# Scan of a state-space layer: the norm's product ahead of the drive, the projection and its copy-out one step earlier

## The chip, the cores and the metric

One core of one Trainium2 chip. The metric is the device time of the whole kernel in microseconds (us), the median of 3 runs.

## The reference, cut to what matters

```python
def step(h, inp):                       # h: [B, 256, 16], L = 256 steps, B = 32
    dA_t, dB_t, x_t, C_t, t = inp
    h = h * dA_t + dB_t * x_t[:, :, None]
    nrm = jnp.sqrt(jnp.sum(h * h, axis=(1, 2), keepdims=True))
    fac = jnp.minimum(20.0 / (nrm + 1e-08), 1.0)
    h = jnp.where(t % 10 == 0, h * fac, h)
    y = jnp.einsum('bdn,bn->bd', h, C_t) + D_param * x_t
    return (h, y)
...
x_ssm = jnp.swapaxes(ys, 0, 1)
x_out = x_ssm * (gate * jax.nn.sigmoid(gate)) @ W_out.T
scale = jax.nn.sigmoid(residual_scale) * 0.5
return x + scale * x_out
```

A mixture of experts gates this result, and an attention layer with a ternary projection follows it.

## The kernel before

The kernel runs three stages one after the other: experts with the inputs of the scan, the scan, and attention. The change acts in the scan. The state h (128 x 1024, float32) is kept as 32 batches x 4 rows of states on the partitions. In each of the 256 steps ScalarE makes dA (Tanh, then Exp in two halves), TensorE makes the drive U of a later step, and VectorE makes a = h·dA and h = a + U, each in two halves. Every four steps (a tile j) TensorE contracts h with C into Y, VectorE multiplies it with the gate, and TensorE turns the result and projects it; ScalarE copies both out of the accumulator N. Every tenth step ScalarE squares h, TensorE sums the squares over partitions, VectorE reads the sum, GpSimd makes the factor, and the next step's h waits for it. Each engine does its instructions in the order of its loop; semaphores counted with `norm_at`, `turn_at` and `project_at` order the three users of N.

Of the kernel before, what the change touches and what calls it, by code (L numbers as in the profile page):

```python
# [25 lines left out]
STEPS = 10  # L26
# [829 lines left out]
def scan_phase(nc, io, scratch):  # L856
# [4 lines left out]
    with ExitStack() as ctx:  # L861
# [61 lines left out]
        def norms_until(t):  # L923
            return min(t // STEPS + 1, NC)

        def norm_at(t):
            return t // STEPS + max(t - 3, 0) // 4 + max(t - 6, 0) // 4

        def turn_at(j):
            return 2 * j + norms_until(4 * j + 6)  # L930

        def project_at(j):
            return 2 * j + 1 + norms_until(4 * j + 9)

        block = ctx.enter_context(nc.Block())

# [1 line left out]
        def _(sp):  # L938
# [27 lines left out]
            def store(j):  # L966
                sp.wait_ge(n_rd.sem, n_rd.at(project_at(j)))
                sp.dma_start(scratch["so"][j * P:(j + 1) * P, :], so[:, j % 2]).then_inc(so_st[j % 2], 16)
# [35 lines left out]
        @block.tensor  # L1004
        def _(pe):
            pe.wait_ge(w_load, 16 * 4)

            def drive(t):
                j, q, s = t // 4, t % 4, t // 4 % RING
                if q == 0:  # L1010
                    pe.wait_ge(t_ld[s], 16 * NT * (j // RING + 1))
                if t >= 2:
                    pe.wait_ge(v_ok.sem, v_ok.at(t - 2, 4))
                for n in (0, 2, 1, 3):
                    r = slice(n // 2 * B, n // 2 * B + B)
                    mm = pe.matmul(U[:, t % 2, n // 2, n % 2 * DI:(n % 2 + 1) * DI],  # L1016
                                   bd[r, s, q, n % 2 * P:(n % 2 + 1) * P], dtx[r, s, q], start=True, stop=True)
                    if n % 2:
                        mm.then_inc(u_ok.sem, 1)

            def norm(t):
                i = t // STEPS
                pe.wait_ge(sq_ok.sem, sq_ok.at(i, 2))
                if norm_at(t):
                    pe.wait_ge(n_rd.sem, n_rd.at(norm_at(t) - 1))
                for half in range(2):
                    mm = pe.matmul(N[:, 384:385], blocks[:], ssq[:, i % 2, half:half + 1], start=(half == 0),
                                   stop=(half == 1))
                mm.then_inc(n_ps.sem, 1)

            def turn(j):
                pe.wait_ge(yg_ok.sem, yg_ok.at(j))
                if turn_at(j):
                    pe.wait_ge(n_rd.sem, n_rd.at(turn_at(j) - 1))
                for c in range(2):
                    mm = pe.transpose(N[:, c * P:(c + 1) * P], yg[:, c * P:(c + 1) * P], ident[:])
                mm.then_inc(n_ps.sem, 1)

            def project(j):
                pe.wait_ge(n_rd.sem, n_rd.at(project_at(j) - 1))  # L1040
                pe.wait_ge(n_rd.sem, n_rd.at(turn_at(j)))
                for c in range(2):
                    mm = pe.matmul(N[:, DI:DI + D], yT[:, c], out_w[:, c], start=(c == 0), stop=(c == 1))  # L1043
                mm.then_inc(n_ps.sem, 1)

            def direct(j):
                if j:
                    pe.wait_ge(yg_ok.sem, yg_ok.at(j - 1))
                for c in range(2):
                    pe.matmul(Y[:, 0:DI], xc[:, j % RING, c], d_diag[:, c], start=(c == 0), stop=False,  # L1050
                              skip_group_check=True)

            def contract(j):
                s = j % RING
                pe.wait_ge(v_ok.sem, v_ok.at(4 * j + 3, 4))
                if norms_until(4 * j + 3):
                    pe.wait_ge(c_ok.sem, c_ok.at(norms_until(4 * j + 3) - 1))
                for n in range(4):
                    for q in range(4):
                        mm = pe.matmul(Y[q * B:(q + 1) * B, 0:DI], cd[:, s, q, n * B:(n + 1) * B],  # L1060
                                       h[:, (4 * j + q) % HR, n * DI:(n + 1) * DI], start=False, stop=(n == 3),
                                       skip_group_check=True)
                mm.then_inc(y_ok.sem, 1)

            drive(0)
            drive(1)
            for t in range(L):
                j = t // 4
                if t + 2 < L:
                    drive(t + 2)  # L1070
                if t % STEPS == 0:
                    norm(t)
                if t == 0:
                    direct(0)
                if t % 4 == 0 and j:
                    contract(j - 1)
                if t % 4 == 1 and j > 1:
                    project(j - 2)
                if t % 4 == 2 and j:
                    direct(j)  # L1080
                    turn(j - 1)
            contract(NTILE - 1)
            project(NTILE - 2)
            turn(NTILE - 1)
            project(NTILE - 1)

        @block.scalar
        def _(act):
            act.wait_ge(a_load, 16 * 2)
            af = a16[:].rearrange("p n d -> p (n d)")  # L1090
            act.activation(af, af, ACT.Tanh, scale=0.5 / (5.0 + 1e-8)).then_inc(aset, 1)
            act.wait_ge(aset, 1)
            act.activation(af, af, ACT.Exp, scale=10.0).then_inc(a_ok, 1)
            act.activation(scale[:], scale[:], ACT.Tanh, scale=0.5).then_inc(aset, 1)

            def decay_tanh(t):
                act.wait_ge(z_ok.sem, z_ok.at(t))
                act.activation(z[:, t % ZR], z[:, t % ZR], ACT.Tanh, scale=-1.0 / 16).then_inc(th_ok.sem, 1)  # L1098

            def decay_exp(t, half):  # L1100
                if half == 0:
                    act.wait_ge(th_ok.sem, th_ok.at(t))
                if t:
                    act.wait_ge(v_ok.sem, v_ok.at(t - 1, half + 1))
                at = slice(half * WH, (half + 1) * WH)
                act.activation(dA[:, at], z[:, t % ZR, at], ACT.Exp, scale=16.0).then_inc(dA_ok.sem, 1)  # L1106

            def turned(j):
                act.wait_ge(n_ps.sem, n_ps.at(turn_at(j)))
                act.activation(yT[:].rearrange("p c t -> p (c t)"), N[:, 0:DI], ACT.Copy).then_inc(n_rd.sem, 1)  # L1110

            def projected(j):
                act.wait_ge(n_ps.sem, n_ps.at(project_at(j)))
                if j >= 2:
                    act.wait_ge(so_st[j % 2], 16 * (j // 2))
                act.activation(so[:, j % 2], N[:, DI:DI + D], ACT.Copy, scale=scale[:, 0:1]).then_inc(n_rd.sem, 1)  # L1116

            def norm(t):
                i = t // STEPS
                for half in range(2):  # L1120
                    act.wait_ge(v_ok.sem, v_ok.at(t, 3 + half))
                    act.activation(sq[:, half], h[:, t % HR, half * WH:(half + 1) * WH], ACT.Square,
                                   accum_out=ssq[:, i % 2, half:half + 1]).then_inc(sq_ok.sem, 1)

            def scale_c(t):
                act.wait_ge(fac_ok.sem, fac_ok.at(t // STEPS))
                rows = cd[:, t // 4 % RING, t % 4]
                act.wait_ge(t_ld[t // 4 % RING], 16 * NT * (t // 4 // RING + 1))
                act.activation(rows, rows, ACT.Copy, scale=fac[:, 0:1]).then_inc(c_ok.sem, 1)

            act.wait_ge(a_ok, 2)
            decay_tanh(0)
            decay_tanh(1)
            decay_exp(0, 0)
            decay_exp(0, 1)
            for t in range(L):
                j = t // 4
                if t + 1 < L:
                    decay_exp(t + 1, 0)
                    decay_exp(t + 1, 1)  # L1140
                if t % 4 == 2 and j > 1:
                    projected(j - 2)
                if t % STEPS == 0:
                    norm(t)
                if t + 2 < L:
                    decay_tanh(t + 2)
                if t % STEPS == 0:
                    scale_c(t)
                if t % 4 == 3 and j:
                    turned(j - 1)  # L1150
            projected(NTILE - 2)
            turned(NTILE - 1)
            projected(NTILE - 1)
# [617 lines left out]
```

## Time and profile before

| | before |
|---|---|
| time, median of 3 (range) | 1846.91 us (1845.08 to 1847.97) |
| the profiled execution's own time | 1846.92 us |
| span of the profiled execution | 1845.1 us |
| mean granted TensorE clock, share of full speed | 0.874 |
| TensorE matmul busy | 1522.8 us (83%) |
| VectorE busy | 1463.3 us (79%) |
| ScalarE busy | 1173.9 us (64%) |
| GpSimd busy | 1093.5 us (59%) |

The busy shares are averages over three stages with different limits; the scan takes roughly the span from 700 to 1450 us. What a change in it is worth has to be read from the order of the instructions within its steps.

### The profile page before, as it was taken

Reading aid. Unit: us, or ns where it says so; the run is one execution under the profiler, and the core shown is the slowest. Engines: PE = TensorE matmul, PEld = TensorE weight load, DVE = VectorE, ACT = ScalarE, POOL = GpSimd, SP = SyncE. Lnnn points to the kernel's source line nnn. Section 1 sums busy time; section 2 is a strip of 40 time slices with the busy share of each in tenths; the row PEclk is TensorE's granted clock in tenths of the full one; section 3 lists DMA queues with packets and bytes.
Section 4 is the critical chain, followed back from the end, with each engine's and each line's share of the span. In section 5 each row is a group of like instructions: output and inputs, shape, how many; then the busy total and the mean of one; then the engine's idle time right before and its main releaser. Section 6 shows DMA issues by size and latency. Waiting matters only on the chain. (4 is left out here: it accounts for less than half of the span.)

```text
span 1845.1 us, 33311 instructions
## 1 busy us (share of the span) xinstructions
PE 1522.8 (83%) x10392; PEld 916.8 (50%) x10392; DVE 1463.3 (79%) x2711; ACT 1173.9 (64%) x1916; POOL 1093.5 (59%) x724
## 2 busy tenths in 40 slices
PE   4998899998888877888888888888888477787866
PEld 2444444444444434555555555555555266665652
DVE  4788888787888756888889888888889378788757
ACT  3556555555556537888788887888888355555534
POOL 3555555555555537878878787787878433333300
PEclk8999989999999996888788887888878698989978
DMA  4555555666555578555565555555555312121002
GB/s 133 158 172 155 171 155 169 177 186 194 181 154 164 153 227 170 137 138 145 139 152 137 136 146 141 149 137 143 144 143 132 111 50 68 45 60 54 2 1 91
DMA packets 275110, 245.50 MB, mean 133 GB/s; under 512 B 22832, under 2 KB 245040, under 8 KB 274992
## 3 DMA queue, kind: packets, MB, share of 16 engines
q1 hardware_dynamic: 274992, 244.05, 48.3%
q8 instruction: 58, 0.95, 0.2%
q14 instruction: 60, 0.49, 0.1%
HBM read 159.56 MB, written 84.41 MB: 132 GB/s over the span
## 5 line engine op out<-in xcount | busy, mean ns | idle before, releaser
L991 POOL TENSOR_TENSOR s_z<-s_a,s_dtb 128x1024 f32<-128x1024 f32 x256 | 596.3, 2364 | 8.4 <-DMA s_dtb<-dt 8.4
L1016 PE MATMUL s_U<-s_dtx,s_bd 32*128 32x256 f32 x2048 | 334.1, 449 | 103.5 <-DVE s_h L1182 71.4
L328 POOL TENSOR_TENSOR m_hid<-m_hb,m_cb 128x512 f32<-128x512 f32 x128 | 201.6, 1575 | 277.9 <-DVE m_hb L681 277.9
L1167 DVE TENSOR_TENSOR s_a<-s_h,s_dA 128x512 f32<-128x512 f32 x512 | 326.8, 679 | 34.0 <-ACT s_dA L1106 33.2
L1016 PEld LDWEIGHTS s_U<-s_dtx,s_bd 32*128 32x128 f32 x2048 | 198.9, 207 | 209.9 <-DVE s_h L1182 121.3
L1106 ACT ACTIVATE s_dA<-s_z 128x512 f32<-128x512 f32 x512 | 286.3, 592 | 11.9 <-DVE s_a L1167 6.1
L1182 DVE TENSOR_TENSOR s_h<-s_a,s_U 128x512 f32<-128x512 f32 x460 | 293.3, 677 | 0.0
L1098 ACT ACTIVATE s_z<-s_z 128x1024 f32<-128x1024 f32 x256 | 267.0, 1043 | 5.2 <-POOL s_z L991 5.2
L550 ACT ACTIVATE m_sl<-m_gu 128x512 f32<-128x512 f32 x144 | 85.7, 595 | 226.0 <-PE m_gu L386 225.7
L1060 PE MATMUL s_Y<-s_h,s_cd 128*32 128x256 f32 x2048 | 187.0, 529 | 0.2 <-DVE s_h L1182 0.2
L385 PE MATMUL m_gu<-m_xnT,m_gate_w 128*128 128x512 f32 x288 | 160.2, 640 | 0.0
L386 PE MATMUL m_gu<-m_xnT,m_up_w 128*128 128x512 f32 x288 | 156.2, 625 | 0.0
L397 PE MATMUL m_py<-m_hid,m_down_w 128*128 128x512 f32 x288 | 151.9, 610 | 1.5 <-POOL m_hid L328 1.5
L681 DVE TENSOR_TENSOR m_hb<-m_sl,m_gu 128x512 f32<-128x512 f32 x128 | 87.7, 686 | 78.3 <-ACT m_sl L550 73.8
L1060 PEld LDWEIGHTS s_Y<-s_h,s_cd 128*32 128x32 f32 x2048 | 78.7, 147 | 95.1 <-issue 63.3
L386 PEld LDWEIGHTS m_gu<-m_xnT,m_up_w 128*128 128x128 f32 x288 | 58.7, 204 | 76.3 <-issue 76.3
L1428 PE MATMUL a_V<-a_w,a_x 128*128 128x128 f32 x528 | 78.5, 311 | 21.2 <-issue 21.2
L397 PEld LDWEIGHTS m_py<-m_hid,m_down_w 128*128 128x128 f32 x288 | 57.0, 199 | 76.5 <-issue 70.0
L997 POOL TENSOR_TENSOR s_fac<-s_n,s_cst 128x1 f32<-128x1 f32 x26 | 14.3, 549 | 132.5 <-DVE s_n L1186 132.5
L1536 ACT ACTIVATE a_e<-a_e 128x1024 f32<-128x1024 f32 x33 | 34.9, 1057 | 85.3 <-DVE a_e L1592 85.3
L1116 ACT ACTIVATE s_so<-s_N,s_scale 128x128 f32<-128x128 f32 x64 | 23.4, 365 | 101.0 <-PE s_N L1043 101.0
L1428 PEld LDWEIGHTS a_V<-a_w,a_x 128*128 128x128 f32 x528 | 74.8, 223 | 25.1 <-issue 24.2
(180 smaller groups left out, 2728.5 us busy)
## 6 DMA issues: line engine op xcount, KB each, us to landing
m_cb<-cs SPq DMA_DIRECT2D x64, 512.0 KB, 8.4
bcd<-m_bcd SPq DMA_DIRECT2D x32, 1024.0 KB, 12.0
s_dtb<-dt SPq DMA_DIRECT2D x256, 128.0 KB, 2.9
s_dtx<-dtx SPq DMA_DIRECT2D x128, 128.0 KB, 3.0
s_bd<-bcd SPq DMA_DIRECT2D x128, 128.0 KB, 3.1
s_cd<-bcd SPq DMA_DIRECT2D x256, 64.0 KB, 2.9
G<-m_G SPq DMA_DIRECT2D x16, 512.0 KB, 3.0
xc<-m_xc SPq DMA_DIRECT2D x16, 512.0 KB, 11.7
```

The source lines that it names most:

```text
L328: pool.tensor_tensor(hid[:, s], hb[:, s], cb[:, p, j], ALU.mult).then_inc(hid_ok.sem, 1)
L385: pe.matmul(gu[:, s, 0], gate_w[:, j * P:(j + 1) * P], xnT[:, p], start=True, stop=True)
L386: pe.matmul(gu[:, s, 1], up_w[:, j * P:(j + 1) * P], xnT[:, p], start=True, stop=True).then_inc(gu_ok.sem, 1)
L397: pe.matmul(py[:], down_w[:, j], hid[:, s], start=(j == 0), stop=(j == NJ - 1)).then_inc(down_ok.sem, 1)
L991: pool.tensor_tensor(z[:, t % ZR].rearrange("p (n d) -> p n d", n=4), a16[:], dtb[:, j % RING, t % 4].unsqueeze(1).broadcast_to([P, 4, DI] ...
L1016: mm = pe.matmul(U[:, t % 2, n // 2, n % 2 * DI:(n % 2 + 1) * DI], bd[r, s, q, n % 2 * P:(n % 2 + 1) * P], dtx[r, s, q], start=True, stop= ...
L1060: mm = pe.matmul(Y[q * B:(q + 1) * B, 0:DI], cd[:, s, q, n * B:(n + 1) * B], h[:, (4 * j + q) % HR, n * DI:(n + 1) * DI], start=False, sto ...
L1098: act.activation(z[:, t % ZR], z[:, t % ZR], ACT.Tanh, scale=-1.0 / 16).then_inc(th_ok.sem, 1)
L1106: act.activation(dA[:, at], z[:, t % ZR, at], ACT.Exp, scale=16.0).then_inc(dA_ok.sem, 1)
L1167: v.tensor_tensor(a[:, at], h[:, (t - 1) % HR, at], dA[:, at], ALU.mult).then_inc(v_ok.sem, 1)
L1182: v.tensor_tensor(h[:, t % HR, at], a[:, at], U[:, t % 2, half], ALU.add).then_inc(v_ok.sem, 1)
L1428: mm = pe.matmul(V[:, c], x4[:, hf * HC + c].rearrange("p j q -> p (j q)"), wv, start=True, stop=True)
```

## The change

At each tenth step TensorE's product for the norm is issued ahead of the drive of step t+2. The projection of tile j-2 is issued behind the contraction in step 4j; it was issued behind the drive of step 4j+1. ScalarE copies it out in its iteration 4j+1, which was 4j+2. The counts that guard N follow the new order.

```diff
         def norm_at(t):
-            return t // STEPS + max(t - 3, 0) // 4 + max(t - 6, 0) // 4
+            return t // STEPS + max(t - 3, 0) // 4 + max(t - 5, 0) // 4
...
         def project_at(j):
-            return 2 * j + 1 + norms_until(4 * j + 9)
+            return 2 * j + 1 + norms_until(4 * j + 8)
...
             for t in range(L):
                 j = t // 4
+                if t % STEPS == 0:
+                    norm(t)
                 if t + 2 < L:
                     drive(t + 2)
-                if t % STEPS == 0:
-                    norm(t)
                 if t == 0:
                     direct(0)
                 if t % 4 == 0 and j:
                     contract(j - 1)
-                if t % 4 == 1 and j > 1:
+                if t % 4 == 0 and j > 1:
                     project(j - 2)
...
                 if t + 1 < L:
                     decay_exp(t + 1, 0)
                     decay_exp(t + 1, 1)
-                if t % 4 == 2 and j > 1:
+                if t % 4 == 1 and j > 1:
                     projected(j - 2)
```

## Rows read from the trace of the kernel before

**Rows 1.** The timeline in a group without a norm: start, duration in us, engine, line, operation.
```profile
1102.57 1.04 ACT L1098 ACTIVATE s_z<-s_z 128x1024 f32<-128x1024 f32 x1
...
1103.22 1.13 PE L1016 MATMUL s_U<-s_dtx,s_bd 32*128 32x256 f32 x8
1103.65 1.12 ACT L1106 ACTIVATE s_dA<-s_z 128x512 f32<-128x512 f32 x2
...
1104.29 0.71 PE L1043 MATMUL s_N<-s_out_w,s_yT 128*128 128x128 f32 x4
...
1105.28 1.27 DVE L1167 TENSOR_TENSOR s_a<-s_h,s_dA 128x512 f32<-128x512 f32 x2
```

**Rows 2.** The view of line L1116, ScalarE's idle time before it: releaser, us, times.
```profile
  PE s_N L1043: 101.0, 58
```

**Rows 3.** Groups of VectorE, 800 to 1400 us: xcount, busy us, mean ns, idle before.
```profile
L1167 DVE TENSOR_TENSOR s_a<-s_h,s_dA 128x512 f32<-128x512 f32 x414 | 264.3, 679 | 23.6 <-ACT s_dA L1106 22.9
...
L1186 DVE TENSOR_SCALAR s_n<-s_N 128x1 f32<-128x1 f32 x20 | 3.2, 158 | 31.3 <-PE s_N L1027 31.3
```

## The prediction
> The scan is paced by one chain through two engines. VectorE makes the decayed state a, ScalarE its factor: iteration t ends with the Tanh for step t+2 and iteration t+1 begins with the Exp that uses it. ScalarE runs in order, so whatever stands before that Tanh also delays the factor of step t+2.
>
> In an ordinary group of four steps [rows 1] the last step's Tanh started at 1102.57, its Exp at 1103.65, and a used it at 1105.28. The copy-out used to stand behind this Exp; now it stands ahead of this Tanh, where ScalarE is free at 1102.6. The projection's product ended at 1105.00; without the 1.13 us drive and its 0.07 us gap ahead of it, it ends near 1103.8 to 1104.3. Copy 0.37, Tanh 1.04 and half an Exp 0.56 follow: a can start near 1106.4 instead of 1105.28, so even this group loses 1.1 us.
>
> Most groups have a slower contraction. ScalarE waited 101.0 us for the product in 58 copies [rows 2], 1.74 us each, against 0.27 us here. That puts the product's end 1.5 us later, and a loses about 2.1 to 2.6 us there. Removed is the old wait of a for its factor, 23.6 us in 52 groups [rows 3], 0.45 us each, perhaps wholly. Net about 1.6 us over 62 groups: plus 99 us.
>
> The norm's product no longer stands behind a drive. VectorE waited 31.3 us for it in 20 norms [rows 3], 1.57 us each; at most a drive's 1.13 us can go, and where the drive had ended before the squares were ready only the copy's 0.37 us ahead of them goes. I take 0.75 us in 26 norms: minus 20 us. Sum: 1847 + 99 - 20 = 1926 us.
>
> The strongest way to the other side: ScalarE has enough lead for the copy to find its product ready, only the norm's gain is left, and the kernel ends at 1828 us. The 101.0 us of waiting speak against it, since the product comes forward by only 1.2 us but the copy by a whole step of about 2.4 us.
>
> Predicted: 1925 us, range 1888 to 1955; faster 0.04, within 0.2% 0.02, slower 0.94.

## The result

The time before is the median of 4 runs here, one more than the table ahead of the change had.

| | before | after |
|---|---|---|
| time, median (range) | 1846.93 us (1845.08 to 1847.97) | 2001.37 us (1992.06 to 2004.04) |
| the profiled execution's own time | 1846.92 us | 1999.21 us |
| span of the profiled execution | 1845.1 us | 1997.4 us |
| granted TensorE clock, whole kernel | 0.874 | 0.838 |
| TensorE matmul busy | 1522.8 us (83%) | 1584.8 us (79%) |
| VectorE busy | 1463.3 us (79%) | 1467.5 us (73%) |

The changed kernel is slower: ratio 1.0824, 95% interval 1.0802 to 1.0845, or 154 us more. VectorE's busy time rose by 4 us only, so nearly all of the loss is waiting.

VectorE in the scan, the lines view of the kernel before from 700 to 1500 us and of the changed one from 700 to 1615 us, which hold the whole scan. After the bar stand busy us and mean ns, then the idle time ahead of the group with its releaser. [rows 3] showed two of these groups over a shorter stretch.

```profile
L1167 DVE TENSOR_TENSOR s_a<-s_h,s_dA 128x512 f32<-128x512 f32 x512 | 326.8, 679 | 34.0 <-ACT s_dA L1106 33.2
...
L1192 DVE TENSOR_TENSOR s_yg<-s_G,s_Y 128x256 f32<-128x256 f32 x64 | 26.6, 416 | 11.4 <-PE s_Y L1060 11.4
L1186 DVE TENSOR_SCALAR s_n<-s_N 128x1 f32<-128x1 f32 x26 | 4.1, 158 | 42.1 <-PE s_N L1027 42.1
```

The changed kernel, the same view:

```profile
L1167 DVE TENSOR_TENSOR s_a<-s_h,s_dA 128x512 f32<-128x512 f32 x512 | 327.9, 682 | 154.5 <-ACT s_dA L1106 154.5
L1182 DVE TENSOR_TENSOR s_h<-s_a,s_U 128x512 f32<-128x512 f32 x460 | 294.1, 681 | 0.1
...
L1192 DVE TENSOR_TENSOR s_yg<-s_G,s_Y 128x256 f32<-128x256 f32 x64 | 26.8, 419 | 41.2 <-PE s_Y L1060 41.2
L1186 DVE TENSOR_SCALAR s_n<-s_N 128x1 f32<-128x1 f32 x26 | 4.1, 158 | 37.0 <-PE s_N L1027 37.0
```

Three differences make up the loss: a waits 120.5 us more for its factor, the gate's product waits 29.8 us more for the contraction, the norm's reader 5.1 us less. Together that is 145 of the 152 us by which the spans differ. Another 2 us are VectorE's own instructions in these groups, which took a little longer. Split by the step within a group, the wait of a for its factor was 34.0 us in the steps 4j and nothing elsewhere; in the changed kernel 138.8 of the 154.5 us stand in the steps 4j+3, the ones behind the copy-out, and 8.2 us are left in the steps 4j. The drive never holds VectorE up (0.1 us before h), although the projection now stands ahead of it.

ScalarE's idle time before the copy-out, the view of line L1116 in the changed kernel, against 101.0 us in 58 copies in [rows 2]:

```profile
  PE s_N L1043: 241.9, 64
```

That is 3.78 us each. The timeline of one ordinary group of the changed kernel shows both waits:

```profile
1106.13 1.28 DVE L1167 TENSOR_TENSOR s_a<-s_h,s_dA 128x512 f32<-128x512 f32 x2
...
1106.27 2.08 PE L1016 MATMUL s_U<-s_dtx,s_bd 32*128 32x256 f32 x8 [1.26 <-DVE s_h L1182]
1107.22 1.12 ACT L1106 ACTIVATE s_dA<-s_z 128x512 f32<-128x512 f32 x2
...
1108.28 3.64 PE L1060 MATMUL s_Y<-s_h,s_cd 128*32 128x256 f32 x32
...
1111.85 1.07 PE L1043 MATMUL s_N<-s_out_w,s_yT 128*128 128x128 f32 x4
1111.99 0.42 DVE L1192 TENSOR_TENSOR s_yg<-s_G,s_Y 128x256 f32<-128x256 f32 x1 [0.99 <-PE s_Y L1060]
...
1112.95 0.37 ACT L1116 ACTIVATE s_so<-s_N,s_scale 128x128 f32<-128x128 f32 x1 [4.62 <-PE s_N L1043]
1113.22 1.05 ACT L1098 ACTIVATE s_z<-s_z 128x1024 f32<-128x1024 f32 x1
1114.30 1.12 ACT L1106 ACTIVATE s_dA<-s_z 128x512 f32<-128x512 f32 x2
...
1114.93 1.28 DVE L1167 TENSOR_TENSOR s_a<-s_h,s_dA 128x512 f32<-128x512 f32 x2 [2.52 <-ACT s_dA L1106]
```

ScalarE ends the Exp of step 4j+2 at 1108.3 and does nothing for 4.62 us. Only then come the copy, the Tanh, half of the Exp of step 4j+3, and a. It is 8.8 us from a of step 4j+1 (1106.13) to a of step 4j+3 (1114.93); in the group of [rows 1] the same two stood 5.1 us apart.

The group also shows the drive ahead of the contraction, the contraction and the product at long durations: 2.08, 3.64 and 1.07 us. In the group of [rows 1] the product took 0.71 us, and the other two, which stand just ahead of those rows, 1.13 and 1.93 us:

```profile
1100.30 1.13 PE L1016 MATMUL s_U<-s_dtx,s_bd 32*128 32x256 f32 x8 [1.15 <-DVE s_h L1182]
...
1101.36 1.93 PE L1060 MATMUL s_Y<-s_h,s_cd 128*32 128x256 f32 x32
```

That was a fast group; the kernel before has slow ones too. One matmul of the contraction, mean over the whole scan, first before and then after the change:

```profile
L1060 PE MATMUL s_Y<-s_h,s_cd 128*32 128x256 f32 x2048 | 187.0, 529 | 0.2 <-DVE s_h L1182 0.2
```

```profile
L1060 PE MATMUL s_Y<-s_h,s_cd 128*32 128x256 f32 x2048 | 205.1, 570 | 2.0 <-DVE s_h L1182 2.0
```

Windows over the group of the changed kernel (PEclk is the granted clock, 0.50 the 1.2 GHz level, 1.00 the 2.4 GHz level):

```profile
core 0: us, PE busy (x) PEld busy (x) DVE busy (x) ACT busy (x) POOL busy (x), PEclk, DMA share, GB/s
1103.00:1108.00 5.00, 2.86 (x16) 1.86 (x16) 5.00 (x10) 4.97 (x9) 5.00 (x3) 0.78 0.73 194
1108.00:1112.00 4.00, 4.00 (x35) 1.53 (x33) 3.01 (x7) 0.34 (x1) 2.82 (x2) 0.50 0.00 0
1112.00:1116.00 4.00, 4.00 (x26) 3.13 (x26) 1.48 (x3) 3.01 (x5) 0.00 (x0) 0.92 0.55 142
```

In the 5 us of the first row TensorE was busy for 2.86 us. The low level is there at the latest from 1106.2 us on, so through the drive and the whole contraction, behind two idle gaps of 1.35 and 1.26 us; from 1113 us on the level is 1.00 again, while VectorE still waits for its factor.

### The profile page after: what moved, and what is told of

It is laid out like the page before. It is cut to its first block and busy times, and to the rows that moved or that the text cites. A ratio compares the mean times of both kernels' runs of the same rounds, so it can differ in the third digit from the quotient of the medians.

```text
span 1997.4 us, 33311 instructions
## 1 busy us (share of the span) xinstructions
PE 1584.8 (79%) x10392; PEld 971.2 (49%) x10392; DVE 1467.5 (73%) x2711; ACT 1174.1 (59%) x1916; POOL 1092.9 (55%) x724
## 5 line engine op out<-in xcount | busy, mean ns | idle before, releaser
L1016 PE MATMUL s_U<-s_dtx,s_bd 32*128 32x256 f32 x2048 | 343.8, 473 | 127.9 <-DVE s_h L1182 109.5
L1167 DVE TENSOR_TENSOR s_a<-s_h,s_dA 128x512 f32<-128x512 f32 x512 | 327.9, 682 | 154.5 <-ACT s_dA L1106 154.5
L1016 PEld LDWEIGHTS s_U<-s_dtx,s_bd 32*128 32x128 f32 x2048 | 219.4, 226 | 199.3 <-DVE s_h L1182 141.3
L1060 PE MATMUL s_Y<-s_h,s_cd 128*32 128x256 f32 x2048 | 205.1, 570 | 2.0 <-DVE s_h L1182 2.0
L1116 ACT ACTIVATE s_so<-s_N,s_scale 128x128 f32<-128x128 f32 x64 | 23.5, 368 | 241.9 <-PE s_N L1043 241.9
## 6 DMA issues: line engine op xcount, KB each, us to landing
xc<-m_xc SPq DMA_DIRECT2D x16, 512.0 KB, 11.4
```

Of the source, the lines that this page charges most:

```text
L1167: v.tensor_tensor(a[:, at], h[:, (t - 1) % HR, at], dA[:, at], ALU.mult).then_inc(v_ok.sem, 1)
```

## The experiments

### The copy-out alone put back

```diff
-                if t % 4 == 1 and j > 1:
+                if t % 4 == 2 and j > 1:
                     projected(j - 2)
```

> The changed kernel (2001.4 us), with ScalarE's copy-out alone back in iteration 4j+2, behind the Exp of step 4j+3; the projection stays behind the contraction and the norm's product ahead of the drive. Theory A (the copy waits ahead of the Tanh and Exp of step 4j+3, and VectorE's a waits behind it): the idle time of a before its factor falls from 154.5 us to under 25, below the 34.0 us of the kernel before, because the product now comes a drive earlier; the time is 1815 to 1850 us. Rival B (the early projection itself costs: it stands ahead of the drive of step 4j+3 on TensorE, and keeps the clock low during the contraction): the time stays above 1900 us, with VectorE waiting for the drive or for the contraction.

Measured: 1810.4 us (1804.3 to 1813.8), ratio 0.979 to before, interval 0.9752 to 0.9827. VectorE, lines view of this kernel from 700 to 1500 us:

```profile
L1167 DVE TENSOR_TENSOR s_a<-s_h,s_dA 128x512 f32<-128x512 f32 x512 | 326.7, 678 | 12.6 <-ACT s_dA L1106 12.6
L1182 DVE TENSOR_TENSOR s_h<-s_a,s_U 128x512 f32<-128x512 f32 x460 | 293.6, 678 | 5.7 <-PE s_U L1016 4.8
...
L1192 DVE TENSOR_TENSOR s_yg<-s_G,s_Y 128x256 f32<-128x256 f32 x64 | 26.5, 415 | 19.6 <-PE s_Y L1060 19.6
...
L1186 DVE TENSOR_SCALAR s_n<-s_N 128x1 f32<-128x1 f32 x26 | 4.1, 158 | 17.5 <-PE s_N L1027 17.5
```

One condition moved by one iteration is worth 191 us. The wait of a fell from 154.5 to 12.6 us. Rival B falls: projection and norm's product stayed where the change put them, and the kernel is faster than before. The early projection is not free, though: against the kernel before, the gate's product waits 8.2 us more and h 5.7 us more, 4.8 us of it for the drive. What outweighs this is a, 21.4 us less, and the norm's reader, 24.6 us less. The time lies 5 us below the range expected.

### The copy-out behind the Tanh in its new iteration

```diff
-                if t % 4 == 1 and j > 1:
-                    projected(j - 2)
                 if t % STEPS == 0:
                     norm(t)
                 if t + 2 < L:
                     decay_tanh(t + 2)
+                if t % 4 == 1 and j > 1:
+                    projected(j - 2)
```

> The changed kernel with the copy-out still in iteration 4j+1, but behind the Tanh of step 4j+3 and still ahead of its Exp. Theory A: only copy (0.37 us) and half an Exp then lie between the product and a, the Tanh's 1.04 us is done inside the old wait, so each of the 64 groups gets back about 1.1 us: the idle time of a falls from 154.5 to about 85 us and the kernel takes about 1930 us (1910 to 1950). Rival B: the order within ScalarE's iteration does not matter, within 10 us of 2001.

Measured: 1880.6 us (1875.8 to 1895.2), ratio 1.020, interval 1.0143 to 1.0257. The same view of this kernel:

```profile
L1167 DVE TENSOR_TENSOR s_a<-s_h,s_dA 128x512 f32<-128x512 f32 x512 | 327.1, 679 | 67.6 <-ACT s_dA L1106 67.6
...
L1192 DVE TENSOR_TENSOR s_yg<-s_G,s_Y 128x256 f32<-128x256 f32 x64 | 26.7, 417 | 21.0 <-PE s_Y L1060 21.0
```

The order within the iteration matters, so rival B falls. But 121 us came back where the Tanh's own 1.04 us in 64 groups makes 67 us, and the time is 30 us below the expected range. The granted clock from 740 to 1340 us was 0.81 here and 0.75 in the changed kernel: with less waiting the clock was higher too. That was not in theory A, and this run alone does not tell how much of the time is the clock's; the filler products below weigh it by itself.

### The norm's product alone moved

```diff
+                if t % STEPS == 0:
+                    norm(t)
                 if t + 2 < L:
                     drive(t + 2)
-                if t % STEPS == 0:
-                    norm(t)
```

> The kernel before (1846.9 us) with only the norm's product moved ahead of the drive. Theory A: in the changed kernel the product follows the squares at once and VectorE's idle time before it fell only from 42.1 to 37.0 us over 26 norms. Without the late copies the squares come no later than before, so the product can gain up to a drive in the norms in which the drive had been in the way; the idle time falls from 42.1 to 25 to 35 us and the kernel takes 1830 to 1842 us. Rival C (the norm's product or the drive behind it is what costs): the kernel is slower than 1850 us.

Measured: 1869.0 us (1866.4 to 1873.7), ratio 1.0119, interval 1.0083 to 1.0155: slower, against theory A. VectorE and TensorE in this kernel, lines views from 700 to 1500 and from 740 to 1340 us:

```profile
L1167 DVE TENSOR_TENSOR s_a<-s_h,s_dA 128x512 f32<-128x512 f32 x512 | 327.1, 679 | 45.9 <-ACT s_dA L1106 45.9
...
L1192 DVE TENSOR_TENSOR s_yg<-s_G,s_Y 128x256 f32<-128x256 f32 x64 | 26.7, 418 | 22.6 <-PE s_Y L1060 22.6
L1186 DVE TENSOR_SCALAR s_n<-s_N 128x1 f32<-128x1 f32 x26 | 4.1, 158 | 38.2 <-PE s_N L1027 38.2
```

```profile
L1016 PE MATMUL s_U<-s_dtx,s_bd 32*128 32x256 f32 x1620 | 262.2, 448 | 46.2 <-DVE s_h L1182 45.8
...
L1027 PE MATMUL s_N<-s_ssq,s_blocks 128*128 128x1 f32 x80 | 17.4, 321 | 40.2 <-ACT s_sq L1122 40.2
```

The norm's reader gained 3.9 us, while a lost 11.9 and the gate's product 11.2 us. TensorE used to make the drive while ScalarE made the squares; now it waits 40.2 us for them (6.8 us in the kernel before in the same stretch). Part of this replaces another wait: its idle time ahead of the drives fell from 69.7 to 46.2 us. Timeline of one such norm:

```profile
1124.65 1.01 PE L1027 MATMUL s_N<-s_ssq,s_blocks 128*128 128x1 f32 x4 [2.66 <-ACT s_sq L1122]
1125.59 2.07 PE L1016 MATMUL s_U<-s_dtx,s_bd 32*128 32x256 f32 x8
...
1127.59 3.35 PE L1060 MATMUL s_Y<-s_h,s_cd 128*32 128x256 f32 x32
```

After 2.66 us of idling the product takes 1.01 us (0.61 in 19 of the 26 norms of the kernel before), the drive 2.07 and the contraction 3.35 us, so everything behind the norm starts later and at first takes long. In 12 groups of the scan, leaving out its ends, the norm falls into step 4j, just ahead of the contraction. There the contraction took 3.49 us on the mean instead of 2.79, and the projection's product ended 9.3 us behind h of step 4j instead of 7.4. In the other 49 groups it ended after 6.1 us, and 6.2 before. So the loss stands where the norm's product is.

### Filler products that hold the clock, in both kernels

```diff
+            def filler(j):
+                for c in range(2):
+                    pe.matmul(Y[:, DI:2 * DI], xc[:, j % RING, c], d_diag[:, c], start=True, stop=True,
+                              skip_group_check=True)
...
                     turn(j - 1)
+                if t % 4 >= 2 and j:
+                    filler(j)
```

In the changed kernel:

> The changed kernel plus filler products on TensorE: in steps 4j+2 and 4j+3, two products of the size of the direct one (1.13 us at the full clock together) write to columns of Y's bank that nobody reads, where TensorE was idle for 1.3 us. Theory D (about half of the loss is the low clock during the contraction: the changed kernel has 0.75 of full speed in the scan against 0.84 before, and all its contractions take 2.9 to 3.6 us, where 1.93 us is a whole one at the full level): with the clock held up the copy waits about 2.4 us instead of 3.8, the idle time of a falls from 154.5 to 75 to 110 us, that of the gate's product from 41.2 to under 15, and the kernel takes 1890 to 1940 us. Rival E (the loss comes from the order alone, and the clock of the contraction plays no part in its size): 1990 us or more, above 2001 if the filler gets in the way of the drives.

In the kernel before:

> The kernel before with the same filler products in steps 4j+2 and 4j+3 that brought the changed kernel from 2001 to 1889 us (there with the granted clock of the scan at 0.93 instead of 0.75). As in that run, the direct term beside the filler in Y's bank is not kept; the work and the waits of everything else are. Theory D (order and clock both have a part in the loss): here the clock rises from 0.84 to over 0.9 as well, the old waits of a (34.0 us), of the gate (11.4 us) and part of the norm's (42.1 us) shrink, and the kernel takes 1795 to 1825 us; the change then costs 65 to 95 us at a held clock, near the 64 times 1.1 us that the order alone gives, and the rest of the 154 us is the clock that it lost. Rival H (the filler only helps after the long stalls of the changed kernel): 1840 us or more, and the change costs under 50 us at a held clock.

Neither kernel keeps the whole result: the filler lies between the direct product of a tile and its contraction, in the same bank, and the direct term (D·x) of most tiles is probably left out. The work and the waits of everything else stay. The Trainium skill, "PSUM — Partial Sum Buffer", "The four PSUM rules", says that a matmul with the start flag clears the written bits of the whole bank, so that the next accumulating one overwrites; that would be this effect, and no run here separates it.

Measured: the changed kernel with filler takes 1889.0 us (1886.1 to 1890.5), the kernel before with filler 1810.9 us (1803.1 to 1811.8). Windows from 740 to 1340 us, first before, then after the change, then before with filler, then changed with filler:

```profile
740.00:1340.00 600.00, 523.48 (x3926) 312.78 (x3922) 525.12 (x903) 491.60 (x827) 496.03 (x229) 0.84 0.56 142
```

```profile
740.00:1340.00 600.00, 479.82 (x3234) 295.44 (x3232) 435.20 (x742) 403.10 (x680) 406.59 (x189) 0.75 0.44 116
```

```profile
740.00:1340.00 600.00, 577.10 (x4586) 377.19 (x4582) 550.75 (x952) 519.90 (x874) 520.93 (x240) 0.97 0.57 150
```

```profile
740.00:1340.00 600.00, 541.75 (x4132) 353.53 (x4134) 500.42 (x857) 467.95 (x787) 472.55 (x218) 0.93 0.52 135
```

With filler a contraction matmul takes 388 ns in the kernel before (529 without) and 414 ns in the changed one (570 without). The expectation said that all contractions of the changed kernel take 2.9 to 3.6 us; over 2.5 us are 58 of the 64 (45 in the kernel before), and with filler 11 of 64 (2 in the kernel before). VectorE in the kernels with filler, lines view of the kernel before and of the changed one (the filler moved the line numbers):

```profile
L1174 DVE TENSOR_TENSOR s_a<-s_h,s_dA 128x512 f32<-128x512 f32 x512 | 327.1, 680 | 11.2 <-ACT s_dA L1113 11.0
...
L1199 DVE TENSOR_TENSOR s_yg<-s_G,s_Y 128x256 f32<-128x256 f32 x64 | 26.4, 413 | 5.5 <-PE s_Y L1065 5.5
```

```profile
L1174 DVE TENSOR_TENSOR s_a<-s_h,s_dA 128x512 f32<-128x512 f32 x512 | 327.3, 680 | 87.2 <-ACT s_dA L1113 87.2
...
L1199 DVE TENSOR_TENSOR s_yg<-s_G,s_Y 128x256 f32<-128x256 f32 x64 | 26.4, 413 | 6.3 <-PE s_Y L1065 6.3
```

More work on TensorE, less time. Near the full clock the change costs 1889.0 - 1810.9 = 78 us. The wait of a makes 76 us of it (87.2 against 11.2 us), 1.2 us in each of 64 groups; the other waits differ by under 4 us each. That is about the cost of the order. Without filler the change costs 154 us, and the other 76 us are put down to the clock, as the filler raised it and changed no order. Both rivals, E and H, fall; the changed kernel with filler lies 1 us below the range expected.

### The norm's product alone put back

```diff
-                if t % STEPS == 0:
-                    norm(t)
                 if t + 2 < L:
                     drive(t + 2)
+                if t % STEPS == 0:
+                    norm(t)
```

> The changed kernel (2001.4 us) with only the norm's product back behind the drive of step t+2; projection and copy-out stay as in the change. The norm's product alone made the kernel before 22 us slower (1869.0 against 1846.9). Theory F (while TensorE waits for the squares ahead of the drive it idles, and drive and contraction then come later and partly at the low clock): the same holds here, the kernel takes 1970 to 1990 us, and the early copy alone accounts for the other 125 to 145 us of the 154. Rival G (with the late copies the squares are late anyway and the norm's product ahead gains again): 2005 us or more.

Measured: 2000.4 us (1995.5 to 2003.9), ratio 1.0813, interval 1.0788 to 1.0839, the changed kernel's time. Lines view of this kernel, 700 to 1615 us:

```profile
L1167 DVE TENSOR_TENSOR s_a<-s_h,s_dA 128x512 f32<-128x512 f32 x512 | 327.6, 681 | 149.9 <-ACT s_dA L1106 149.9
...
L1192 DVE TENSOR_TENSOR s_yg<-s_G,s_Y 128x256 f32<-128x256 f32 x64 | 26.9, 420 | 47.5 <-PE s_Y L1060 47.5
L1186 DVE TENSOR_SCALAR s_n<-s_N 128x1 f32<-128x1 f32 x26 | 4.1, 158 | 42.4 <-PE s_N L1027 42.4
```

Neither F nor G: beside the early copy the norm's place moves waits from one reader to another (a +4.6, gate -6.3, norm -5.4 us when it is ahead), and the two times lie within each other's range. The granted clock from 740 to 1340 us was 0.72 here and 0.75 in the changed kernel, so the waiting for the squares is not the only thing that differs. The early projection with its early copy gives the whole 153 us alone. The projection early without the copy and without the norm's move was not run, so how the 36 us that the kernel gains with the copy put back divide between these two stays open.

## Why the direction was right and the size too small

The prediction was 1925 us, in a range of 1888 to 1955; measured were 2001 us. The main cause of the loss is the copy-out moved one iteration forward on ScalarE: there it stands ahead of the Tanh and the Exp that the next step of VectorE needs, and waits for TensorE's product. With the copy alone put back the kernel takes 1810 us instead of 2001, and VectorE's wait for the factor falls from 154.5 to 12.6 us. About half of the 154 us lost is this order itself (78 us with TensorE's clock held up by extra products) and the other half goes with the TensorE clock, which fell from 0.84 to 0.75 of full speed in the scan.

- **That the copy blocks ScalarE, and VectorE through it: right.** The forecast chain was product, copy, Tanh, half an Exp, then a, 1.97 us from the product's end to a. In the changed kernel a starts 2.01 us behind the product's end on the mean. With the copy moved behind the Tanh only, the kernel took 1881 us. The Trainium skill, "PSUM — Partial Sum Buffer", "Engine vs sequencer instructions", says that ScalarE's queue is strictly first in, first out; the trace agrees, since in one ordinary group ScalarE idled 4.62 us ahead of a copy with the next Tanh behind it.
- **That even an ordinary group loses 1.1 us: right in size for a full clock, but not by its own sum.** With extra products that fill TensorE's idle places (clock 0.97 in the kernel before, 0.93 in the changed one) the change cost 78 us, or 1.2 us in each of 64 groups. The prediction's terms add up to less: a product that ends at 1103.8 to 1104.3 and 1.97 us behind it put a at 1105.8 to 1106.3, which is 0.5 to 1.0 us behind 1105.28. The gap of 0.07 us ahead of the product that it takes off was an overlap (drive from 1103.22 for 1.13 us, product from 1104.29).
- **That the old wait of a is removed: right.** It stood in the steps 4j, 34.0 us in the whole scan; 8.2 us of it are left.
- **That the product would come a drive's length (1.2 us) earlier than before: this is the step that failed.** The durations of TensorE were taken from the old kernel as if they were fixed. From the starts and ends in the traces, mean of 61 of the 64 groups: counted from the h of step 4j, with which the last drive ahead of the contraction can start, the product ended after 6.4 us before the change and after 6.65 us in the changed kernel, so a little later. The drive behind the contraction is gone from ahead of it. But the drive ahead of the contraction took 1.8 us instead of 1.5, the contraction 3.25 instead of 2.9, the product 1.0 instead of 0.7, and the drive started 0.7 us later, as the norm's product now stands ahead of it in some groups. With the copy-out alone put back (clock 0.87) the product did come the forecast 1.2 us earlier, after 5.2 us; with the extra products 0.8 us earlier (4.8 against 5.6). So ScalarE, which reached the copy 2.1 us earlier than before, waited 3.78 us per copy. The wait of a was forecast to grow by 99 us and grew by 120.5 us.
- **A term that was missing: the gate's product waits for the later contraction,** 41.2 us instead of 11.4. The prediction put it at nothing. With extra products on TensorE it waits 6.3 us in the changed kernel and 5.5 us in the kernel before, so this term goes with the clock. It has the same source as the failed step: the contraction ended 1.1 us later after the h of step 4j than before. It is the largest single part of what the sum lacked.
- **The norm's gain of 20 us: wrong for this kernel.** VectorE's wait for the norm's product fell by only 5.1 us. The estimate charged the norm with the drive ahead of it, but not TensorE with waiting for the squares instead of making the drive. In the kernel before, this move alone made it 22 us slower (1869 us). TensorE idled 40.2 us ahead of these products instead of 6.8, while its wait ahead of the drives fell by only 23.5 us (both in 600 us of the scan). In the changed kernel, undoing the move changed nothing (2000 us). A gain of the size did come with the copy-out alone put back: there this wait fell by 24.6 us, from 42.1 to 17.5. Whether the early projection or its clock brought it was not separated.
- **The sum.** Forecast were +99 - 20 = +79 us; the waits show +120.5 + 29.8 - 5.1 = +145 us, of a difference in spans of 152 us. About 2 of the remaining 7 us are longer instructions of VectorE; the rest was not assigned. That the forecast +79 us meets the 78 us at the held clock is in part luck: term by term these are +76 us for a, where +99 was forecast, and -3.6 us for the norm's reader, where -20 was.
- **The strongest way to the other side,** that ScalarE has enough lead for the copy to find its product ready, was rightly held unlikely: it waited 241.9 us in 64 copies, and the time was 2001 us, not 1828.

That the clock accounts for 76 us is the difference of two differences (154 us without the extra products, 78 us with them), and not a measurement of the clock alone. The extra products did not hold it equally in both kernels (0.97 and 0.93), so a small part of the 78 us may be clock as well.

## What to carry to other kernels

An instruction moved to an earlier place in an engine that works in order must find its input ready there; else everything behind it waits. Compare how far the input comes forward with how far the reader does, and name what stands behind it: a copy-out that nobody needs soon belongs behind the work that somebody does.

When a chain gets longer, do not price TensorE's part at the old durations. Here the granted clock of the scan fell from 0.84 to 0.75, and the contraction that everything waited for took 3.25 us instead of 2.9, which lengthened the chain again. Extra products in the idle places of both kernels tell roughly what part of a loss is order and what part is clock.

## What the runs showed of the hardware

Loss fed on loss: with the order unchanged, extra products on TensorE (four in every four steps) made the changed kernel 112 us faster (2001 to 1889) and the kernel before 36 us faster (1847 to 1811). The granted clock of the scan rose from 0.75 to 0.93 and from 0.84 to 0.97. The level was mostly low just when a burst came: 58 of the 64 contractions of the changed kernel took over 2.5 us, where one at the full level takes 1.93. In one group of the changed kernel TensorE was busy for 2.86 us between 1103 and 1108 us, with idle gaps of 1.35 and 1.26 us; the level was 0.50 (1.2 GHz) throughout the contraction from 1108 to 1112 us, and 0.92 in the next 4 us, after that full work. The Trainium skill, "TensorE: Matmul & The Clock Gate", "HAM oscillation — how this bites in real kernels", describes such a swing, where waits ahead of each tile let the clock drop and the tile starts cold; the trace shows the same course, but with waits on VectorE in the place of its waits on DMA, and these, 1.35 and 1.26 us, are shorter than those of the section.
